# Four recurrent layers in one kernel: constant row codes, paired hidden sums, and attentions that project and split q and k inside their own stage

## The edit

Row codes come from a constant that VectorE copies while sorting, in place of three DMA loads of single words. In layer 0 the hidden sums lie two to a PSUM bank, two scan steps run ahead of the first block, the others are spread over quarters of a block, a part of the scatter is issued in the expert stage, and six weight loads are issued before the wait for the scatter. The attentions project and split q and k in pieces, batch by batch, in their own stage; stacks, maxima and sums go by head in place of by pair, the second scores trail by 16 tiles in place of 25, a head's sums and denominators leave in four DMAs (a pair's left in eight), and the last reciprocal is a logarithm and an exponential on ScalarE.

```diff
 def sort_tokens(...):
...
+            nc.vector.tensor_copy(tokens.rearrange("p k j n -> p (k j) n")[:, :, P:P + 1].bitcast(U32),
+                                  kit.c("codes")[:, 0:top * NT].unsqueeze(2))
...
+EARLY_TILES = 11
+def scatter_tile(kit, arrivals, sorted_rows, places, slots_dram, j):
+    for k in range(TOP0):
+        kit.nc.gpsimd.indirect_dma_start(slots_dram, bass.IndirectOffsetOnAxis(ap=places[:, k, j:j + 1], axis=0),
+                                         sorted_rows[:, k, j, :], None).then_inc(arrivals.scattered, 16)
...
 def scan_inputs(...):
-            pool.wait_ge(arrivals.coded, 16)
             pool.wait_ge(arrivals.filled, 16)
-            for j in range(NT):
...
+            for j in range(EARLY_TILES):
+                scatter_tile(kit, arrivals, sorted_rows, places, slots_dram, j)
...
 def experts_and_scan(...):
-    def scan_steps(i, half):
-        return [k for k in range(n_steps) if 3 * k // 2 == 2 * i + half]
+    LEAD = 2
+    def hidden_bank(g):
+        return kit.bank(g // 2 % HIDDEN)[:, g % 2 * ROWS0:(g % 2 + 1) * ROWS0]
+    def scan_steps(i, quarter):
+        return [k for k in range(LEAD, n_steps) if 3 * (k - LEAD) + 1 == 4 * i + quarter]
...
-            for b in range(2):
-                fetch(0, b)
+            for n in range(3):
+                for b in range(2):
+                    fetch(n, b)
             sp.wait_ge(arrivals.scattered, 16 * TOP0 * NT)
...
-                if g >= HIDDEN:
-                    pe.wait_ge(gelu_done, g - HIDDEN + 1)
+                if g >= 2 * HIDDEN and g % 2 == 0:
+                    pe.wait_ge(gelu_done, g - 2 * HIDDEN + 2)
...
+            for k in range(LEAD):
+                spread_step(k)
             turn_rows(0)
...
-                act.wait_ge(hidden, g + 1)
+                act.wait_ge(hidden, g // 2 * 2 + 2)
...
+            for j in range(EARLY_TILES, NT):
+                scatter_tile(kit, arrivals, sorted_rows, places, slots_dram, j)
...
 def attention(...):
-    project(kit, name + "_qk", [(q, wq, xn, bq, None), (k, wk, xn, bk, None)],
-            fills=[(v, 1.0), (ks_f32, BF16_ONES)])
-    with Stage(kit, name + "_prep") as st:
...
-    AHEAD = PAIR_TILES + 9
-    LAG = 2
+    AHEAD = 2 * KT
+    LAG = 4
...
+        def place(g):
+            return g // 2 % 2, (g // 4 * 2 + g % 2) % STACKS
...
+            for i in range(4):
+                project_chunk(i)
+            for j in range(NT):
+                nc.tensor.matmul(kit.bank(j // 4)[:, (j % 4) * P:(j % 4 + 1) * P], kit.slot(xn)[:, j * P:(j + 1) * P],
+                                 kit.w(wv), start=True, stop=True).then_inc(tile_ready, 1)
+            for i in range(4, 8):
+                project_chunk(i)
+            pe.wait_ge(v_ready, 4)
...
                 if t == 0 and c == 0:
-                    pe.wait_ge(placed[a], 16 * 4 * (p + 1))
+                    pe.wait_ge(placed[g % 2], 16 * 4 * (g // 2 + 1))
...
+                if h == 0:
+                    sp.wait_ge(low, 4 * b + 4)
...
-                    for dst, r in ((kit.slot(out), row), (den, row + DH)):
-                        at = b * SEQ + c * CH
-                        sp.dma_start(dst[DH * h:DH * h + DH, at:at + CH], evac[r:r + DH, p % 2]).then_inc(stored[p % 2], 16)
+                    row, at = 32 * j + 16 * (h % 2), b * SEQ + j * QUARTER
+                    sp.dma_start(out_and_den[DH * h:DH * h + DH, :, at:at + QUARTER], evac[row:row + 2 * DH, g % 2]).then_inc(stored[g % 2], 16)
...
+            nc.scalar.preload_act_table_set("natural_log_exp_and_others")
+            for r in range(2):
+                act.wait_ge(stored[r], 16 * 4 * (n_heads // 2))
+            of = den[96:P, SEQ:TOK]
+            nc.scalar.activation(of, of, ACT.Ln).then_inc(logged, 1)
+            act.wait_ge(logged, 1)
+            nc.scalar.activation(of, of, ACT.Exp, scale=-1.0).then_inc(last_inverted, 1)
...
-    start_codes(kit, "c1", arrivals.coded1, tokens, codes_dram)
-    layer_norm(kit, "n1", X, XN, 3, 4)
+    layer_norm(kit, "n1", X, XN, 3, 4, fills=attention_fills(kit, k_stack=5, values=9))
```

More of the change, by code:

```diff
@@ L196, in layer_norm, with _ @@
         block = st.block()
+        @block.gpsimd
+        def _(pool):
+            for memory, value in fills:
+                nc.gpsimd.memset(memory, value)
         @block.tensor
@@ L860, in gelu, with decays, decays_of @@
                 g = group[0]
-                act.wait_ge(hidden, g + 1)
-                nc.scalar.activation(out, kit.bank(g % HIDDEN)[:, 0:ROWS0], ACT.Gelu, bias=bias).then_inc(gelu_done, 1)
+                act.wait_ge(hidden, g // 2 * 2 + 2)
+                nc.scalar.activation(out, hidden_bank(g), ACT.Gelu, bias=bias).then_inc(gelu_done, 1)
                 group[0] = g + 1
[L865 to L876, removed]
+            def decays(k):
+                if k >= 3:
+                    act.wait_ge(shared, k - 2)
+                nc.scalar.preload_act_table_set("exp_and_others")
+                of = slice(k % 2 * SEQ, (k % 2 + 1) * SEQ)
+                nc.scalar.activation(decay[k % 3], kit.slot(delta)[:, of], ACT.Exp,
+                                     scale=a_neg[:, k // 2:k // 2 + 1]).then_inc(decay_ready, 1)
+                nc.scalar.activation(share[k % 3], kit.slot(suffix)[:, of], ACT.Tanh, bias=kit.c("half_log_eps"),
+                                     scale=a_half[:, k // 2:k // 2 + 1]).then_inc(share_ready, 1)
+            def decays_of(i, quarter):
+                for k in scan_steps(i, quarter):
+                    if k + 1 < n_steps:
+                        decays(k + 1)
+            for k in range(LEAD + 1):
+                decays(k)
             for i in range(n_blocks + 2):
-                steps = scan_steps(i + 1, 0) + scan_steps(i + 1, 1)
-                if i == 0:
-                    decays(scan_steps(0, 0) + scan_steps(0, 1))
+                decays_of(i, 0)
                 if i < n_blocks:
@@ L889, in _ @@
                         gelu(second_hidden[(i - 1) % 2][:, m], w[:, HB * HID + m:HB * HID + m + 1])
-                    if m == 1 and steps:
-                        decays(steps)
+                    for quarter in {1: (1, 2), 3: (3,)}.get(m, ()):
+                        decays_of(i, quarter)
         @block.vector
@@ L924, in take_result @@
                                         kit.bank(3)[:, 0:ROWS0].rearrange("p (h n) -> p h n", n=P), bias, ALU.add).then_inc(taken, 1)
+            for k in range(LEAD):
+                scan_step(k)
             take_rows(0)
             for i in range(n_blocks + 2):
[L928 to L933, removed]
+                for quarter in range(4):
+                    if quarter == 2 and i + 1 < n_blocks:
+                        take_rows(i + 1)
+                    for k in scan_steps(i, quarter):
+                        scan_step(k)
                 if i >= 2:
@@ L1091, in attention @@
-    scale = 1.0 / float(np.sqrt(np.float32(DH)))
[L1092 to L1095, removed]
-    AHEAD = PAIR_TILES + 9
-    LAG = 2
+    parted = [(w, 2 * b + c) for b in range(BATCH) for w in range(2) for c in range(2)]
+    rest_of = (q, k)
+    biases = [kit.w(bias) if bias else 0.0 for bias in (bq, bk)]
+    scale = 1.0 / float(np.sqrt(np.float32(DH)))
+    heads = [(b, h) for b in range(BATCH) for h in range(HEADS)]
@@ L1098, in attention @@
+    n_heads = len(heads)
+    n_tiles = KT * n_heads
+    AHEAD = 2 * KT
+    LAG = 4
     RING = 16
+    QUARTER = SEQ // 4
+    HELD = 2 * STACKS
     probs = flat_slots(kit, work, 4).rearrange("p (r t) -> p r t", t=CH)
-    evac = kit.slot(sums)[:, 0:2 * CH].rearrange("p (r t) -> p r t", t=CH)
+    evac = kit.slot(sums)[:, 0:2 * QUARTER].rearrange("p (r t) -> p r t", t=QUARTER)
     den = kit.slot(sums + 1)
-    neg_max = kit.scratch[:, 0:4 * KT].rearrange("p (r a n) -> p r a n", r=2, n=KT)
@@ L1103, in attention @@
-    max_rest = kit.scratch[:, 32:32 + 4 * KT].rearrange("p (r a n) -> p r a n", r=2, n=KT)
-    squares = kit.scratch[:, 128:256].bitcast(BF16).rearrange("p (s r a n) -> p s r a n", s=2, r=2, n=SQ)
+    out_and_den = kit.slots[:, out:sums + 2:sums + 1 - out, :]
+    neg_max = kit.scratch[:, 0:4 * KT].rearrange("p (r n) -> p r n", n=KT)
+    max_rest = kit.scratch[:, 32:32 + 4 * KT].rearrange("p (r n) -> p r n", n=KT)
+    squares = kit.scratch[:, 128:256].bitcast(BF16).rearrange("p (s r n) -> p s r n", s=2, n=SQ)
@@ L1106, in attention @@
     max_parts, turned = squares[:, 0], squares[:, 1]
     with Stage(kit, name) as st:
-        stacked = [st.sem(f"stacked{r}") for r in range(STACKS)]
+        stacked = [[st.sem(f"stacked{half}{r}") for r in range(STACKS)] for half in range(2)]
         scores_a, maxed, max_split, max_turned = map(st.sem, ("scores_a", "maxed", "max_split", "max_turned"))
@@ L1111, in attention @@
         stored, inverted = [st.sem("stored0"), st.sem("stored1")], st.sem("inverted")
+        logged, last_inverted = st.sem("logged"), st.sem("last_inverted")
```

(164 more changed lines are left out.)

160 lines of the change are left out of this document (61 added, 99 removed).

## The program it belongs to

```python
# layer 0: s = selective scan with 16 states; f = top-2 of 8 experts, gelu MLP 128-512-512-128
dA_cumsum = exp(flip(cumsum(flip(dA_shift))))
xs = cumsum(dB_u * dA_cumsum) / (dA_cumsum + 1e-12); y = einsum('bldn,bln->bld', xs, C) + u * D
# layer 1: s = 16-head attention (head width 8); f = top-2 of 8 SwiGLU experts
attn = softmax(einsum('nqhd,nkhd->nqkh', q, k) * scale, axis=-2)
z = einsum('nqkh,nkhd->nqhd', attn, v)
# layer 2: s = attention on normed rows; f = top-2 of 16 experts and a shared one
# layer 3: s = wkv recurrence; f = 16-head attention with biases, then the best of 8 relu experts
```

## Where the time went without the edit

| what | value |
|---|---|
| median time | 2031.59 us |
| profiled execution, its own time | 2025.89 us |
| its span | 2023.9 us |
| busy: TensorE, VectorE, ScalarE, GpSimd | 81%, 67%, 52%, 24% |
| row-maximum reduction (L1231) | 512 of 1217 ns |
| exponential (L1291) | 1024 of 596 ns |
| VectorE busy, 600 to 800 us (attention of layer 1) | 99.65 and 99.36 us in 100 us |
| VectorE busy, 1400 to 1600 us (attention of layer 3) | 99.65 and 99.71 us in 100 us |
| TensorE busy, 200 to 400 us (experts of layer 0) | 90.27 and 86.77 us in 100 us |

### Its profile

The page is one execution under the profiler, slowest core; times in us unless marked ns, Lnnn a source line. Parts: engine busy times, 40 slices in busy tenths (PEclk is TensorE's granted clock), DMA queues, the critical chain, the costliest instruction groups (busy, mean ns, idle before and its releaser), DMA issues. The chain is left out here.

```text
span 2023.9 us, 30931 instructions
## 1 busy us (share of the span) xinstructions
PE 1635.3 (81%) x11260; PEld 841.4 (42%) x11260; DVE 1349.1 (67%) x1758; ACT 1047.3 (52%) x1785; POOL 492.1 (24%) x627
## 2 busy tenths in 40 slices
PE   4268998976499999969589698499999956796995
PEld 2047776764212222248357343212222213255773
DVE  2556656653599999935356454499999945587444
ACT  2356666643259999932223223449999942200223
POOL 0724444540134443416000000123223303000121
PEclk8679999997679999989799598769999977897897
DMA  5433444421132221036200000032221000100231
GB/s 167 137 119 120 146 146 139 131 74 43 19 43 38 37 36 29 16 106 194 82 0 1 0 0 0 11 41 28 32 32 22 11 6 21 46 0 3 86 115 50
DMA packets 82408, 117.88 MB, mean 58 GB/s; under 512 B 29264, under 2 KB 55888, under 8 KB 78704
## 3 DMA queue, kind: packets, MB, share of 16 engines
q1 hardware_dynamic: 63280, 98.54, 19.6%
q0 software_dynamic: 14656, 13.81, 2.3%
q10 hardware_dynamic: 4320, 3.55, 0.7%
HBM read 84.23 MB, written 22.39 MB: 53 GB/s over the span
## 5 line engine op out<-in xcount | busy, mean ns | idle before, releaser
L1291 ACT ACTIVATE slots<-psum 128x512 f32<-128x512 f32 x1024 | 556.4, 596 | 107.7 <-PE psum L1170 91.1
L1231 DVE TENSOR_REDUCE scratch<-psum 128x1 f32<-128x1024 f32 x512 | 587.1, 1217 | 26.4 <-PE psum L1156 24.6
L1156 PE MATMUL psum<-slots 48*128 48x512 bf16 x1024 | 333.1, 410 | 45.7 <-DMA slots<-experts 35.0
L1135 PE MATMUL psum<-slots 128*32 128x256 f32 x4096 | 327.0, 392 | 13.1 <-ACT slots L1144 13.1
L1170 PE MATMUL psum<-slots 51*128 51x512 bf16 x1024 | 312.6, 386 | 0.2
L790 PE MATMUL psum<-slots,experts 128*128 128x256 f32 x920 | 222.1, 398 | 11.7 <-ACT slots L862 11.7
L790 PEld LDWEIGHTS psum<-slots,experts 128*128 128x128 f32 x920 | 180.2, 201 | 46.4 <-ACT slots L862 14.9
L1156 PEld LDWEIGHTS psum<-slots 48*128 48x128 bf16 x1024 | 60.4, 95 | 287.2 <-DVE scratch L1231 198.4
L1135 PEld LDWEIGHTS psum<-slots 128*32 128x32 f32 x4096 | 82.4, 108 | 230.6 <-ACT slots L1291 120.8
L1208 POOL DMA_DIRECT2D slots<-scratch x256 | 144.9, 576 | 54.1 <-DVE scratch L1221 48.7
L2040 POOL DMA_INDIRECT results<-slots x76 | 72.7, 957 | 307.0 <-DVE slots L1898 234.3
(11 more groups left out here) (304 smaller groups left out, 2478.7 us busy)
## 6 DMA issues: line engine op xcount, KB each, us to landing
experts<-experts_in SPq DMA_DIRECT2D x23, 1026.0 KB, 5.1
experts<-experts_in SPq DMA_DIRECT2D x23, 384.0 KB, 3.6
experts<-experts_in SPq DMA_DIRECT2D x15, 578.0 KB, 4.1
slots<-slots SPq DMA_DIRECT2D x61, 129.0 KB, 3.2
experts<-experts_in SPq DMA_DIRECT2D x23, 320.0 KB, 3.0
slots<-experts SPq DMA_DIRECT2D x128, 48.0 KB
experts<-experts_in SPq DMA_DIRECT2D x23, 258.0 KB, 3.4
slots<-results SPq DMA_DIRECT2D x20, 256.0 KB, 4.6
```

Source lines behind the costliest of these rows:

```text
L1135: last = nc.tensor.matmul(kit.bank(7)[32 * j:32 * j + 32, at:at + CH // 2], v[:, KT * b + t, h:h + 2, :], probs[:, (4 * g + j) % RING, at: ...
L1156: last = nc.tensor.matmul(kit.bank(2 * (n % 2) + c), qs[rows, r, t * P:(t + 1) * P], ks[rows, r, c * CH:(c + 1) * CH], start=True, stop=True)
L1231: nc.vector.tensor_reduce(neg_max[:, p % 2, a, t:t + 1], wide_a(n), AX.X, ALU.max, negate=True).then_inc(maxed, 1)
L1291: nc.scalar.activation(probs[:, u % RING, :], bank_b(u), ACT.Exp, scale=scale).then_inc(exped, 1)
```

## Measured

Faster: a run takes 5.4% less time than it did.

The kernel takes 1918.99 us after the change (median of 4, 1913.3 to 1924.78), beside 2029.8 us before (4 runs): ratio 0.9462, 95% interval 0.9415 to 0.9509. The profiled execution took 1924.78 us, its span is 1922.9 us, 101.0 us less than before; it was the longest of its four, and the medians lie 111 us apart.

| stretch | before, us | after, us | gain |
|---|---|---|---|
| start to the scan inputs of layer 0 | 54.4 | 42.4 | 12.0 |
| from there to the end of layer 0's experts and scan | 395.8 | 349.0 | 46.8 |
| of this, first to last expert matmul (the expert loop) | 335.1 | 287.7 | 47.4 |
| from there to the first attention's projection | 62.8 | 61.0 | 1.8 |
| first attention, projection to end | 375.2 | 353.8 | 21.4 |

What follows compares the result with a forecast made beforehand. Both attentions were taken to run at VectorE's pace, 256 row-maximum reductions of 1.217 us each, unchanged. Gains of 32 + 32 + 20 + 3 = 87 us, less 7 us for new waits, gave 1952 us, range 1915 to 1990.

Steps and rivals of the forecast that it cites:

- likeliest case: Whole kernel: 1952 us, from 87 us of gains with 7 us taken back for new waits.
- The expert loop: Layer 0 expert stage: fewer TensorE waits, less costs of table loads and DMA shared with the scatter; gain 20 us.
- the code loads: Two code-load stages go, gaining about 3 us.
- the attentions: Both attentions: shorter ends, 32 us at the entries and 32 us at the tails; 7 us taken back for new waits.
- two scan steps run ahead inside TensorE's first wait: Layer 0: run during the 44.2 us wait for scattered rows, they remove most of 29.8 us waiting for the scan's product.
- loosening the rest: Layer 0: hidden sums in six half banks loosen the remaining waits; no separate size, within the 20 us.
- The feared table loads: Layer 0 expert stage: ScalarE pays more table loads; a cost without its own size, within the 20 us.
- The entry: Each attention, first projection to first score matmul: 31.9 us falls to 15 to 16 us, gain 16 us each.
- The tail: Each attention after its last reduction: shorter trailing, fewer stores, logarithm and exponential for the reciprocal; gain 16 us each.
- maxima placed late: Attentions: a head's maxima have about 8.5 us to be placed and need about 6; 7 us taken back for new waits.
- The strongest way to the other side: Attentions: placing late at every head, 1.4 us over 64 heads, returns the 87 us; about 2034 us; slower given 0.02.

Runs made afterwards that it cites:

- pairs alone: The kernel before with layer 0's hidden sums two to a PSUM bank and nothing else of the change: 2023.79 us, ratio 0.9978.

## Looking back

### Why the prediction held in its total and missed in its terms

The kernel went from 2029.8 to 1919.0 us. That lies inside the forecast range (1915 to 1990 us, likeliest 1952), but 33 us below the likeliest case and 4 us from the range's end, and the forecast terms were not what made the 111 us. The expert loop was put 27 us too low and the code loads about 11 us, the attentions 12 us too high. These errors cancel in part, which is luck: the sum was better than its terms.

**Main cause: the expert loop of layer 0, 47 us and not 20.** The loop, from the first to the last expert matmul, went from 335.1 to 287.7 us. The prediction credited two scan steps run ahead inside TensorE's first wait, for the scattered rows; they were to take away its later waits for the scan's product, that is for VectorE to use one step's rows before TensorE may spread the next. That step is the one that failed: without the two steps ahead, all else kept, the kernel took 1921.4 us and the loop ended 0.6 us later. Filling the first wait gave nothing by itself either: TensorE idled 12.0 us there in place of 44.2, but the expert matmuls, which need the rows, began 60.8 us after the scan inputs and before the change 60.2 us.

Other parts made the gain, each of them nearly useless without the others. Spacing the scan steps singly over quarters of a block, a term that the prediction did not have, took TensorE's waits for the scan's product from 29.8 to 4.2 us; put back to halves, with two steps next to each other, they were 27.3 us again and the kernel took 1942.7 us. Taking ScalarE's decays one step at a time was worth 13 us of loop at that spacing: with them taken together as well the kernel took 1954.1 us. Six half banks for hidden sums, which the prediction named only as loosening the rest, let TensorE work on while ScalarE is away at a scan step for 4.9 us; with one sum per bank again and all else kept the waits for gelus rose to 33.6 us (11.7 before the change), the loop was back at 333.1 us and the kernel at 1959.6 us. The half banks alone on the old kernel gave only 4 us of loop, and 2023.8 us in all. Of the 47 us some 31 are idle time of TensorE and 16 are busy time, the granted clock of the loop going from 0.94 to 0.99: a term that adds waits alone is too small.

The feared table loads came (61 in this loop and its lead, 48 before) and cost nothing that shows with six half banks: TensorE waits for no gelu, and ScalarE was busy 214 of 288 us. The load is 1.28 us in every row here, as the Trainium skill ("ScalarE: Activation LUTs", What ACT_TABLE_LOAD costs) has it. The further 1.38 us of drain that this section counts to a switch do not show: from the end of one activation to the start of the next, with the load between them, pass 1.31 us.

**The code loads: 12 us at the start and about 2 later, not 3 in all.** The prediction counted the two small stages that go and not the first load. Loading 4096 single words ahead of the table fill made the issue of that fill take 13 us on ScalarE's queue, and every engine stood at the barrier behind it. With that one load put back the first matmul came at 22.2 us and not at 8.8 us, and the kernel took 1934.4 us. The prediction read no row of the first 22 us, where that issue stands with 13.01 us. The two later stretches that lost a code stage gained 1.8 and 0.3 us.

**The attentions: the two ends about right, the middle wrong.** The entry, from the first projection to the first scores, was put at a gain of 16 us each and measured 15.2 and 15.9 us. The tail, from the last reduction to the end, was put at 16 us, though the terms given for it (10, 2 and 2.5 us) add up to 14.5; it measured 13.3 us in the first attention and 17.0 us in the second. In the second 9.9 us of these lie before the last copy of sums, where the exponentials trail by 16 tiles, and 7.1 behind it: the stores were 2.5 us shorter, and the logarithm and exponential took 2.1 us where about 4 were forecast. These are readings of the two timelines; no run isolates the entry or the tail.

Seven microseconds were kept back for maxima placed late. A new wait did come, and for another reason: a head's sums leave through two places, and the first head's were stored only after the stacks of 14 heads had been issued, at about 0.7 us a DMA, while the third head's already wanted their place. Before, each place held a pair of heads, so that the third copy came after twice as many heads, and no such stop shows (gaps of 1.3 us). ScalarE's wait stopped the reductions once in each attention, near its 45th tile, for 6.0 and 7.6 us, and all gaps between reductions summed to 10.2 and 12.8 us. Four places for these sums in place of two, and no other edit, took the gaps to about 2 us, the stretch from the first to the last reduction 8.3 and 11.2 us down, and the kernel to 1896.0 us, that is ratio 0.935 and not 0.946: the new wait costs the change some 20 us. So the attentions gave 44.6 us together, where 57 (64 less 7) were forecast.

The strongest way to the other side, placing late by 1.4 us at every head, did not come about: with the four places the stretch from the first to the last reduction takes 296.5 us, less than the 297.7 before. The stages between the attentions, 393.0 us before and 397.8 after, show no loss of the change: in the nine profiled executions, of the two kernels and of seven variants that leave these stages alone, they took 388.6 to 397.8 us, 393.0 us or more in the five with a granted clock of 0.867 to 0.874 and 388.6 to 394.3 us in the four with 0.886 to 0.890.

### What to carry to other kernels

Where one engine serves two interleaved pipelines, look at its order of work: here a second step next to the first waited up to 4.2 us for the partner's trip, and the same steps spaced over quarters of a block did so only once. Such spacing pays only with enough buffers between the engines to outlast the longest absence of a partner (here a decay, a tanh and two table loads), so try depth and spacing together; either alone gave 2 to 4 us here, both 47. Read issue rows of DMA queues as work: a load of single words, or a first store behind dozens of loads in one queue's order, stopped engines here that never touch those data. When a buffer's unit is halved, ask whether its places still last as long.

### What the runs showed of the hardware

A DMA of 4096 single words held its queue: the next issue took 13.0 us in place of 0.59 us, and the queue had 4320 packets in place of 208, that is 4112 more for 4096 words. That is what the Trainium skill ("DMA: Bandwidth & Descriptors", Rules for kernel authors) says of a non-contiguous last dimension, one descriptor per element; the packet count, about one for each word, agrees.

The granted clock of the expert loop was 0.94 of full speed with 43.0 us of idle time and 0.99 with 11.5 us. Idle time alone does not settle it: with one hidden sum per bank TensorE idled longest, 45.1 us, and the clock was 0.96; with pairs alone it idled 37.7 us at 0.94.
